# Transposing the attention heads as float32, and splitting them into halves afterwards

**Trace summary.** One profiled execution on the slowest core, in us unless ns is written; L12 is line 12 of the kernel. 1 busy time (PEld: TensorE's weight loads), 2 busy tenths in 40 slices (PEclk: granted clock), 3 DMA queues, 4 the chain that ended last, 5 costly groups with the idle time before them and its releaser, 6 DMA issues.

```text
span 553.3 us, 20244 instructions
## 1 busy us (share of the span) xinstructions
PE 418.8 (76%) x8320; PEld 331.9 (60%) x8320; DVE 412.7 (75%) x642; ACT 320.6 (58%) x475; POOL 238.0 (43%) x234
## 2 busy tenths in 40 slices
PE   2664999999999999999959577761303999999840
PEld 2322777778787887777757467660303776666630
DVE  5798799888989899999939867888882444444417
ACT  3457777877887788887838354662210544444313
POOL 2140444455443444345403354570005677777730
PEclk9889899999999999999979978996655999999985
DMA  7001411111111112122201100000201111111225
GB/s 272 11 6 47 130 42 37 40 38 35 39 39 37 36 35 76 45 75 74 74 16 42 40 1 0 0 2 1 77 0 30 40 51 49 54 50 52 49 94 159
DMA packets 22456, 27.57 MB, mean 50 GB/s; under 512 B 6754, under 2 KB 15330, under 8 KB 22244
## 3 DMA queue, kind: packets, MB, share of 16 engines
q1 hardware_dynamic: 19812, 21.09, 13.2%
q0 software_dynamic: 2560, 5.25, 3.2%
HBM read 13.21 MB, written 4.72 MB: 32 GB/s over the span
## 4 chain that ended last, share of the span: by engine, by line
PE 42%; DVE 27%; ACT 8%; issue 8%; POOL 6%; DMA 5%; SPq 2%; POOLq 0%; DVEq 0%; ACTq 0%
PE ps L1208 6%; DVE arena L866 5%; PE ps L1193 5%; ACT arena L662 5%; PE ps L1209 5%; PE ps L1210 4%; DVE arena L918 4%; PE ps L1098 3%; POOL scratch_y L566 3%; DMA C<-scratch_h,arena 3%; PE ps L1100 3%; PE ps L1099 2%; PE ps L1242 2%; PE ps L1299 2%; SPq L436 2%
## 5 line engine op out<-in xcount | busy, mean ns | idle before, releaser
L513 POOL TENSOR_SCALAR_AFFINE_SELECT arena<-arena 128x256 f32<-128x256 f32 (+1 forms) x112 | 106.6, 970 | 166.2 <-ACT arena L662 165.9
L866 DVE TENSOR_TENSOR arena<-arena 128x1024 f16<-128x1024 f32 x128 | 160.6, 1275 | 17.1 <-POOL arena L513 10.1
L662 ACT ACTIVATE arena<-ps,sqb 128x1024 f32<-128x1024 f32 x128 | 135.4, 1113 | 20.1 <-PE ps L1229 18.1
L1208 PEld LDWEIGHTS ps<-arena 128*128 128x128 bf16 x896 | 82.5, 97 | 30.1 <-issue 24.4
L1208 PE MATMUL ps<-arena 128*128 128x65 f16 x896 | 96.2, 195 | 1.6 <-DVE arena L866 1.0
L1209 PE MATMUL ps<-arena 128*128 128x64 f16 x896 | 95.3, 196 | 0.0
L1210 PE MATMUL ps<-arena 128*128 128x65 f16 x896 | 94.7, 192 | 0.0
L720 ACT ACTIVATE arena<-ps,b1s 128x128 f32<-128x128 f32 x160 | 45.6, 367 | 79.9 <-PE ps L1100 79.8
L1210 PEld LDWEIGHTS ps<-arena 128*128 128x128 f16 x896 | 84.1, 100 | 0.0
L1209 PEld LDWEIGHTS ps<-arena 128*128 128x128 bf16 x896 | 84.1, 98 | 0.0
L555 POOL DMA_INDIRECT C<-scratch_h,arena x40 | 41.4, 1035 | 57.4 <-DVE arena L1043 45.5
(11 more groups left out here) (239 smaller groups left out, 1319.3 us busy)
## 6 DMA issues: line engine op xcount, KB each, us to landing
arena<-w_dram SPq DMA_DIRECT2D x8, 512.0 KB, 3.6
arena<-w2h SPq DMA_DIRECT2D x64, 32.0 KB, 2.3
arena<-w2l SPq DMA_DIRECT2D x64, 32.0 KB, 2.1
C<-scratch_y SPq DMA_DIRECT2D x4, 512.0 KB, 5.4
xs<-x_dram SPq DMA_DIRECT2D x4, 256.0 KB, 3.7
arena<-wvT_dram SPq DMA_DIRECT2D x1, 1024.0 KB, 8.5
arena<-w1h SPq DMA_DIRECT2D x32, 32.0 KB, 2.0
arena<-w1l SPq DMA_DIRECT2D x32, 32.0 KB, 2.0
```

The lines of the kernel that those rows point to most:

```text
L513: return nc.gpsimd.affine_select(out=ap, in_=ap, compare_op=ALU.is_ge, fill=0.0, base=0, pattern=[[0, ap.shape[1]], [1, P]], channel_multi ...
L662: nc.scalar.activation(A32[g % A_BUFS], Sb[i % S_BUFS], ACT.Square, bias=sqb[:, 0:1], scale=SQ_SCALE).then_inc(sq_done, 1)
L866: nc.vector.tensor_tensor(Alo[g % A_BUFS], a, hi, ALU.subtract).then_inc(lo_done, 1)
L1208: mm(y, hi[rows, off:off + P], vv[:, 0:HD + 1], start=first and m == 0, stop=True, skip_group_check=True)
```

**Old kernel.**

| | before |
|---|---|
| time, median of 3 runs (lowest to highest) | 556.48 us (555.82 to 557.16) |
| time of the profiled execution | 555.0 us |
| span in its trace | 553.3 us |
| mean granted TensorE clock (1 is 2.4 GHz) | 0.913 |
| busy, share of the span: PE, DVE, ACT, POOL | 76%, 75%, 58%, 43% |
| loop around the change: first transpose, last gating | 319.91 us, 375.5 us |
| L538 GpSimd normalisation, one tile | 1.91 us |
| L918 VectorE subtraction, shortest, median, longest | 1.207, 1.210, 2.918 us |
| L696, L697 ScalarE copies, median | 1.023, 1.018 us |

**Task.**

```python
out = (y1 + y2) * z[..., None]                              # 16 heads of 64, per token
out = out.transpose(0, 2, 1, 3).reshape(b, n, H * HD)       # (2, 1024, 1024)
return out @ Wout.T                                         # (2, 1024, 128)
...
x = x + ga * attention(h)
h = layernorm(x) * (1 + cb) + sb                            # then the experts
```

**Patch.** The heads are transposed as float32 (eight transposes per tile) into two PSUM banks. ScalarE then rounds them to a float16 half, and VectorE subtracts that half from the float32 values in PSUM to get the low float16 half. VectorE's order in a step changes with it, and the buffers `anl` and the bfloat16 identity go.

```diff
-        anl = [view(20480 + 2048 * i, [H, HD], F16) for i in range(2)]
-        aTh = [view(8192 + 2048 * i, [PAIRS, P], BF16) for i in range(2)]
+        aTh = [view(8192 + 2048 * i, [PAIRS, P], F16) for i in range(2)]
...
+        def wide(b):
+            return ps[:, 2 * b:2 * b + 2, :].rearrange("p a b -> p (a b)")
...
                     act.wait_ge(at_ps, t * 2 + (b + 1) + 2)
                     act.wait_ge(o_ps, t * 2 + (b + 1))
-                    nc.scalar.activation(aTh[b].rearrange("p a t -> p (a t)"), ps[:, 2 * b, :].bitcast(BF16), ACT.Copy)
-                    nc.scalar.activation(aTl[b].rearrange("p a t -> p (a t)"), ps[:, 2 * b + 1, :].bitcast(F16), ACT.Copy)\
-                      .then_inc(at_copied, 1)
+                    nc.scalar.activation(aTh[b].rearrange("p a t -> p (a t)"), wide(b), ACT.Copy).then_inc(at_hi, 1)
...
             def attention_low(t, b):
-                v.wait_ge(an_done, t * 2 + (b + 1))
-                v.wait_ge(at_ps, t * 2 + (b + 1))
-                hi = an[b].bitcast(BF16).rearrange("p h (e two) -> p h e two", two=2)[:, :, :, 1]
-                nc.vector.tensor_tensor(anl[b], an[b], hi, ALU.subtract).then_inc(anl_done, 1)
+                v.wait_ge(at_hi, t * 2 + (b + 1))
+                v.wait_ge(o_ps, t * 2 + (b + 1))
+                nc.vector.tensor_tensor(aTl[b].rearrange("p a t -> p (a t)"), wide(b), aTh[b].rearrange("p a t -> p (a t)"),
+                                        ALU.subtract).then_inc(at_lo, 1)
...
             nc.vector.tensor_copy(id16, id32[:])
-            nc.vector.tensor_copy(idb16, id32[:])
-            for b in range(B):
-                attention_low(0, b)
+            v.sem_inc(at_lo, 2)
+            attention_low(0, 0)

             def step_vector(t):
+                attention_low(t, 1)
+                gated(t, 0)
+                residual(t, 0)
                 attention_low(t + 1, 0)
-                gated(t, 0)
-                attention_low(t + 1, 1)
-                residual(t, 0)
                 gated(t, 1)
                 row_statistics(t, 0)
                 residual(t, 1)
...
             step_vector(BT - 2)
+            attention_low(BT - 1, 1)
...
             def transpose_heads(t, b):
-                pe.wait_ge(anl_done, t * 2 + (b + 1))
-                pe.wait_ge(at_copied, t * 2 + (b + 1))
-                hi = an[b].bitcast(BF16).rearrange("p h (e two) -> p h e two", two=2)[:, :, :, 1]
+                pe.wait_ge(an_done, t * 2 + (b + 1))
+                pe.wait_ge(at_lo, t * 2 + (b + 1))
                 for p in range(PAIRS):
-                    for src, ident16, bank, dt in ((hi, idb16, 2 * b, BF16), (anl[b], id16, 2 * b + 1, F16)):
-                        last = nc.tensor.transpose(ps[:, bank, :].bitcast(dt)[:, P * p:P * (p + 1)],
-                                                   src[:, 2 * p:2 * p + 2].rearrange("p s e -> p (s e)"), ident16)
+                    last = nc.tensor.transpose(wide(b)[:, P * p:P * (p + 1)], an[b][:, 2 * p:2 * p + 2].rearrange("p s e -> p (s e)"), id32[:])
                 last.then_inc(at_ps, 1)

             def project(t, b):
-                pe.wait_ge(at_copied, t * 2 + (b + 1) + 2)
+                pe.wait_ge(at_lo, t * 2 + (b + 1) + 2)
                 pe.wait_ge(g_done, t * 2 + (b + 1))
```

More of the change, by code:

```diff
@@ L147, in adaln_block @@
         an = [view(4096 * i, [H, HD], F32) for i in range(2)]
-        anl = [view(20480 + 2048 * i, [H, HD], F16) for i in range(2)]
-        aTh = [view(8192 + 2048 * i, [PAIRS, P], BF16) for i in range(2)]
+        aTh = [view(8192 + 2048 * i, [PAIRS, P], F16) for i in range(2)]
         aTl = [view(12288 + 2048 * i, [PAIRS, P], F16) for i in range(2)]
         id16 = view(19456, [P], F16)
-        idb16 = view(19712, [P], BF16)
         tmp = [view(16384 + 512 * i, [D], F32) for i in range(2)]
@@ L332, in adaln_block @@
         an_done = sem("normalized")
-        anl_done = sem("attn_lo_done")
+        at_hi = sem("attnT_hi")
+        at_lo = sem("attnT_lo")
         at_ps = sem("attn_transposed")
-        at_copied = sem("attnT_copied")
         o_ps = sem("out_products")
@@ L689, in _ @@
                 chunk_hi(j)
-            act.sem_inc(at_copied, 2)
             with act.Fori(0, BT) as t:
```

**After the run.** The kernel now needs 1.2% less time.

| | before | after |
|---|---|---|
| time, median (lowest to highest) | 556.82 us (555.82 to 558.46), 4 runs | 550.12 us (547.12 to 550.55), 4 runs |
| ratio, 95% interval | | 0.9881 (0.9851 to 0.9912) |
| span in the trace | 553.3 us | 548.7 us |
| step of two tiles, steady state | 6.64 us | 5.96 us |
| VectorE's subtraction, shortest, median, longest | 1.207, 1.210, 2.918 us | 1.206, 1.211, 1.225 us |

The change made the kernel 6.7 us faster by the medians (8.3 to 4.9 us by the interval).

The account below looks back on a forecast made before the run. The prediction took the loop to be bound by a ring through the held subtraction and transposes, then by TensorE; 2 (loop) + 1.5 (start) - 0.5 (end) = 3 us gained, giving 553.3 us, range 549.8 to 558.5.

Parts of the forecast that it names:

- the hold: Attention loop: VectorE's subtraction takes 2.74 us beside GpSimd's normalisation, and the next tile's transposes wait for it.
- PSUM escapes it: VectorE's subtraction, made a PSUM read: not held up by the normalisation, as a PSUM read inside one took 0.29 us.
- the price of the transposes: TensorE: a tile's eight float32 transposes take 1.8 us, read from eight float32 loads that took 1.83 us.
- what bounds the new loop: TensorE, needing 2 x (1.8 + 1.39) = 6.4 us a step of two tiles, a gain of 0.25 us a step.
- this chain: Loop: residual adds meet the normalisation, the queued subtraction delays products some 1 us a step; 561.5 us, slower 0.18.
- Loop: Attention loop, TensorE-bound after the change: gains 0.25 us a step, about 2 us in eight steps.
- Start: First transposes start near 317 instead of 319.9; long transposes at a halved clock give back about half, leaving 1.5 us.
- End: End of the loop, with the subtraction behind the last transposes: gives back 0.5 us.

**Why the prediction was right in its direction, and half the size.**

**The main cause.** In the loop GpSimd's normalisation and VectorE's operations with two SBUF operands exclude each other. Before, every second subtraction of the loop, 1.21 us long, was held to between 2.52 and 2.92 us, and the transposes waited for it. The change lets the subtraction read PSUM, where it took 1.206 to 1.225 us in every tile. With fills that read no SBUF in the normalisation's place, the old stage (from the reciprocal ahead of the loop to the last gating) took 45.8 us and the changed one 46.0 us, against 61.3 and 53.7 us with the normalisation: the hold costs 15.5 us before and 7.7 us after, and the difference is the whole gain of the stage.

**Right: the hold, and that PSUM escapes it.** The forecast read the hold from a 2.74 us subtraction beside a normalisation, and took the escape from a small PSUM read that kept its 0.29 us inside one. Both held at the full size of 128x1024. With the subtraction moved back to an SBUF copy the kernel took 557.27 us, with the same copy made but PSUM read 551.95 us. (What got longer there was not the subtraction but what met it: the normalisation, up to 2.90 us, and the adds, a median of 1.56 us.) What counts is the number of operands in SBUF, not PSUM as such: the row statistics, which read one operand and that in SBUF, also kept their 0.29 us inside a normalisation. Yet one operand does not make every operation safe: a cast of the identity, with one operand in SBUF, took 1.94 us beside the normalisation, where 0.23 us is its time elsewhere.

**Wrong: the price of the transposes.** The forecast gave a tile's eight float32 transposes 1.8 us, because eight float32 loads near the start of the trace had taken 1.83 us. They took 0.86 us, about what 16 short ones had taken (16 x 0.058 = 0.93 us). The number of loads was right, since a transpose is one load; their pace was not. In that row each load lasted 333 ns, as long as such loads last at a granted clock of 0.50; in the steady loop it was 1.00, and there a load of a float32 matmul lasted 192 ns and one of a transpose 141 ns. The same trace had a nearer row: just ahead of the stage, at 313.38 us, eight float32 loads took 0.97 us. By it TensorE needs 2 x (0.97 + 1.39) = 4.7 us a step, and it was busy 4.73. Nor was the row one of eight matmuls: it was four, of two loads each. Eight true matmuls in the transposes' place took 1.86 us in the loop, as sixteen loads at the full pace; that this is near 1.83 is chance. The Trainium skill, "Perfetto Trace Analysis", section "Transposes", says that logical transposes should use the transpose operation and not a standard matmul, because of logic that skips the arithmetic. The times here, 0.86 against 1.86 us, bear out the advice; the logic itself no run shows.

**Wrong: what bounds the new loop.** The forecast made TensorE the limit, 6.4 us a step. With transposes as true matmuls this is what happened: 6.36 us, TensorE busy throughout, 552.16 us in all, 4.0 us below the 556.19 us that the kernel before took beside it. With the real transposes TensorE was busy only 4.73 us of a step of 5.96 us. The limit was the residual add, two SBUF operands, held by the normalisation from 0.29 to a median of 1.07 us, with the next subtraction queued behind it. With fills in the normalisation's place the adds took at most 0.293 us and a step 4.88 us. The forecast named this chain, but only as a way to become slower than before; it came true and left a gain.

**Luck.** These two misses pull in opposite directions: with the loads at their true pace and nothing held, the forecast's own sum for the loop would have been 8 x (6.64 - 4.7), some 15 us of gain, and the held adds took most of that back. That the measured 550.12 us still fell into the range of 549.8 to 558.5 us, 0.3 us above its lower end, is luck by this sum and no sign of a right account of the loop.

**The sum.** Loop: 2 us forecast, 5.7 measured from the first tile's first copy by ScalarE to the last tile's. Start: 1.5 forecast, 3.5 measured up to the first copy. The transposes did start without the subtraction and a cast in front, 3.1 us sooner behind the reciprocal. The forecast let long transposes give back half of that at a halved clock. The granted clock was only 0.60 from 318 to 325 us, in both traces, but the loads of the first two tiles took just 1.06 and 1.56 us, and nothing was given back. Much of this too is the hold, as the cast had been held for 1.94 us: with fills the changed kernel's start was only 1.2 us shorter than that of the kernel before. End: 0.5 us forecast to be given back, 1.55 measured: the last subtraction starts at 366.92, behind an add that was held for 1.87 us, and there not by the normalisation but by GpSimd's later work on a bias. With fills that add took 0.27 us, and the changed kernel's end was only 0.35 us longer than that of the kernel before. So 3.5 + 5.7 - 1.55 = 7.7 us in the stage where 3 were forecast; the medians of the whole kernel differ by 6.7 us. (A gain of 3 us from 556.5 gives 553.5 us, where the forecast wrote 553.3.)

**What stays open.** That the hold accounts for the gain is shown by the fills, which also leave out the multiplication, in one execution of each kernel; there TensorE was busy 95% and 97% of the loop, so a small worth of the new order would not show. With fills the changed start was 1.2 us shorter, the loop 1.0 us longer and the end 0.35 us longer; why the loop got longer was not tried. What the saved ScalarE copy is worth beside the normalisation is not settled either: with a second copy added to the changed kernel it took 1.8 us more by the medians, and the intervals of the two ratios overlap.

**What to carry to other kernels.**

When an operation in the trace takes its own time plus what is left of another engine's operation, look at where both read: moving one operand of the VectorE operation to PSUM ended the hold here, while the work stayed the same. Then look at the next VectorE operation with two SBUF operands, since the hold passed to it: an add of 0.29 us came to bound the loop. And before a row is used as a price, see how many loads an instruction of the program makes and at what pace they ran: eight float32 loads took 1.83 us near the start of the trace and 0.97 us just ahead of the changed stage.

**What the runs showed that had not been expected.**

- The hold works both ways: with the subtraction reading an SBUF copy, one that started 0.45 us earlier stretched the normalisation from 1.91 to 2.52 us.
- More TensorE work made the VectorE side free: float32 matmuls in place of transposes added about 2 us of loads per step, but the step grew only by 0.40 us, because the adds (0.29 us) no longer met a normalisation.
- ScalarE's copy of 1024 elements out of PSUM took 1.02 us from float32 as well as from 16 bits.
